# A graph network on Trainium2: the second GIN layer's last product in plain fp32, the next tile's sums first, the norm once per two tiles

## The chip, the cores and the metric

The kernel runs on one core of a Trainium2 chip. The time is device microseconds of one execution. Three executions of the kernel before took 4238.19, 4244.61 and 4243.48 us, the median being 4243.48.

## The reference

There are 100000 nodes with 128 features and 50000 edges (`src`, `dst`, sorted by `dst`). Two residual blocks follow each other. The first is a pair of GIN layers, the second a pair of GCN layers. What matters here is the second GIN layer:

```python
h = relu(layernorm(x))
agg = segment_sum(h[src], dst); h = h + agg          # GIN layer 1
h = relu(relu(h @ W1a + b1a) @ W1b + b1b)            # 128 -> 256 -> 256
agg = segment_sum(h[src], dst); h = h + agg          # GIN layer 2
x = x + (relu(h @ W2a + b2a) @ W2b + b2b)            # 256 -> 256 -> 128
h = relu(layernorm(x))                               # input of the GCN block
```

## The kernel before

The nodes are cut into 196 tiles (`S`) of 512 (`R`): 128 partitions with T = 4 nodes each. The program runs in stages one behind the other: `prepare` (lists, weights, degrees), `gin_first`, `gin_second`, and `gcn` twice. The `general_pass` between them does work only for inputs whose edges don't fit the windows. Each stage is a software pipeline: every engine runs its own loop over tiles (`run_pipeline`, which calls `step(s, p)` with p = s modulo the number of buffers), and the order inside a step is written by hand, with semaphores between the engines. Each engine runs its instructions strictly in that order. `hold` is a wait of the queues of SP and GpSimd.

In `gin_second`, tile s takes this path. SP loads the tile's own rows of `h1` (512 KB, `own`). GpSimd copies 3 x 128 source indices (`ix`) and issues three indirect gathers of rows of 256 floats (`gat`); the edges of a tile lie in W = 3 windows. ScalarE rounds the gathered rows to `gat_hi` (L1301), and GpSimd forms the rest `gat_lo` (L1224). VectorE builds a one-hot matrix `hot` for each window (L1237). TensorE transposes the own rows into PSUM `psT` (L1364) and adds the gathered rows by products with `hot` (L1368): then `psT` holds h + agg with the features on the partitions. The products with weights are made to fp32 precision out of three fp32r products, lo by hi, hi by lo and hi by hi (the helper `product`, L47 to L49). For that ScalarE rounds `psT` to `ht_hi` (L1316) and VectorE forms `ht_lo` (L1276). `psA` (L1348, L47 to L49) is the hidden layer, two halves of 128 features by 512 nodes, its bias added by a product of ones. ScalarE makes `at_hi` (L1310), VectorE `at_lo` (L1269). `psC` (six products of 512 columns) is the layer's output with the features on the partitions; ScalarE evicts it with its bias to `bt` (L1296), and TensorE transposes it back to nodes on partitions, `psB` (L1377). VectorE adds the residual x, `xs` (L1284), and takes the statistics of the layer norm (L1243). Eight operations on 128x4 numbers (L1245 to L1263) and a square root on ScalarE (`dev`, L1304) give scale and shift, with which ScalarE normalises (`hn`, L1320). SP stores `xs` and `hn`.

The steps are skewed: in step s TensorE does `psA` of tile s, the sums `psT` of tile s+1, `psB` of s-2 and `psC` of s-1, in this order; VectorE does the small operations of s-3, `hot` of s+2, `at_lo` of s, `ht_lo` of s+1, `xs` of s-2. Nearly all tiles have two buffers.

In `prepare`, ScalarE's queue loads biases (`brow`) and weights (`w_all`), VectorE splits the biases into three bf16 rows (L468 to L476), ScalarE and VectorE split all weights into hi and lo. The stage `gcn` multiplies its sums with weights in plain fp32: `psZ` (L1540), four products per tile of 128x128 with 128 columns.

## Time and profile before

| what | us |
|---|---|
| median of three executions | 4243.48 |
| the profiled execution | 4236.8 |
| its span, first to last instruction | 4234.8 |
| TensorE busy | 3882.6 (92%) |
| VectorE busy | 3564.6 (84%) |
| GpSimd busy | 2553.4 (60%) |
| ScalarE busy | 2378.1 (56%) |

Times are microseconds unless marked ns. The engines are PE (TensorE's products), PEld (its weight loads), DVE (VectorE), ACT (ScalarE), POOL (GpSimd) and SP (the queue that issues DMAs). "Busy" is the union of an engine's instructions; products overlap, so the start of the next one tells more of their cost than a duration does. A queue marked SPq, ACTq or POOLq only issues transfers. Names have the stage ahead: `b_` is `gin_second`, `a_` `gin_first`, `c_` `gcn`.

### The profile page before, as it was taken

The numbers are of one execution on the slowest core, as the hardware profiler recorded it, in microseconds if no ns is written. First come the engines' busy times: TensorE is split into PE (matmuls) and PEld (weight loads), VectorE is DVE, ScalarE is ACT, GpSimd is POOL, SyncE is SP. The second block draws the span as 40 slices with busy tenths as digits, with TensorE's granted clock in tenths as the row PEclk, the third lists the DMA queues.
The fourth block names the chain that finished last, engine by engine and source line by source line (L and its number), as shares of the span: only waits on it lengthen the run. The fifth ranks groups of instructions, "written<-read, shape, count | busy, mean of one in ns | idle before, by whom it ended". The sixth has DMA issues, their size and how long they took to land. (4 is left out here: it accounts for less than half of the span.)

```text
span 4234.8 us, 105817 instructions
## 1 busy us (share of the span) xinstructions
PE 3882.6 (92%) x25348; PEld 3260.5 (77%) x25348; DVE 3564.6 (84%) x12046; ACT 2378.1 (56%) x5695; POOL 2553.4 (60%) x2803
## 2 busy tenths in 40 slices
PE   2899999999999899999999999997989987988888
PEld 2788888888888677777777777776777776777777
DVE  6899999999999699999999999997566655888877
ACT  0566666666666566666666666665555555222222
POOL 4444444444444566666666666664777776777776
PEclk9999999999999999999999999999999999999999
DMA  1344444444444576766767667665777776999998
GB/s 29 125 154 149 152 149 149 149 153 150 152 149 150 164 217 222 222 219 222 220 217 224 220 216 224 220 216 187 212 220 218 220 216 198 295 291 292 294 292 272
DMA packets 391763, 851.04 MB, mean 201 GB/s; under 512 B 70240, under 2 KB 71654, under 8 KB 391684
## 3 DMA queue, kind: packets, MB, share of 16 engines
q1 hardware_dynamic: 310664, 667.95, 45.5%
q0 software_dynamic: 79360, 181.48, 18.1%
q10 hardware_dynamic: 1692, 1.06, 0.1%
q8 instruction: 21, 0.34, 0.0%
q14 instruction: 26, 0.21, 0.0%
HBM read 542.09 MB, written 308.51 MB: 201 GB/s over the span
## 5 line engine op out<-in xcount | busy, mean ns | idle before, releaser
L1455 POOL DMA_INDIRECT c_gat<-g_rows,c_ix x980 | 953.7, 973 | 344.4 <-issue 263.0
L1477 DVE SCALAR_TENSOR_TENSOR c_v<-c_psZ,rsdeg,bg_sb 128x128 f32<-128x128 f32 x1568 | 441.3, 344 | 371.3 <-PE c_psZ L1540 360.1
L1217 POOL DMA_INDIRECT b_gat<-h,b_ix x588 | 563.9, 959 | 278.9 <-POOL b_ix L1214 153.3
L1004 POOL DMA_INDIRECT a_xg<-in_x_dram,a_ix x588 | 559.3, 951 | 278.3 <-POOL a_ix L1001 153.3
L1532 PE MATMUL c_psT<-c_hot,c_gat 128*128 128x364 f32 (+5 forms) x2352 | 609.6, 394 | 0.0
L1504 ACT ACTIVATE c_sums<-c_psT 128x512 f32<-128x512 f32 x392 | 234.1, 597 | 650.3 <-PE c_psT L1532 650.3
L1087 ACT ACTIVATE a_xn<-a_xg,a_nmr,a_rstd 128x128 f32<-128x128 f32 x784 | 323.5, 483 | 366.4 <-DVE a_rstd L1050 366.4
L1532 PEld LDWEIGHTS c_psT<-c_hot,c_gat 128*128 128x128 f32 x2352 | 414.6, 190 | 131.6 <-issue 74.4
L47 PE MATMUL a_psB<-w_hi,a_at_lo 128*128 128x256 f32 x1568 | 505.8, 323 | 0.0
L1224 POOL TENSOR_TENSOR b_gat_lo<-b_gat,b_gat_hi 128x768 fp32r<-128x768 f32 x196 | 360.9, 1841 | 221.7 <-ACT b_gat_hi L1301 221.2
L48 PE MATMUL a_psB<-w_lo,a_at_hi 128*128 128x256 f32 x1568 | 438.1, 279 | 0.0
L49 PE MATMUL a_psB<-w_hi,a_at_hi 128*128 128x256 f32 x1568 | 436.2, 278 | 0.0
L1540 PE MATMUL c_psZ<-wg,c_sums 128*128 128x128 f32 x3136 | 415.0, 275 | 0.0
L1540 PEld LDWEIGHTS c_psZ<-wg,c_sums 128*128 128x128 f32 x3136 | 395.6, 191 | 2.6
L1526 PE MATMUL c_psT<-ident,c_own 128*128 128x128 f32 x1568 | 245.8, 280 | 161.3 <-DMA c_gat<-g_rows,c_ix 145.9
L47 PE MATMUL b_psA<-b_ht_hi,w_lo 128*128 128x512 f32 x784 | 383.3, 489 | 0.5 <-DVE b_ht_lo L1276 0.5
L1468 DVE TENSOR_SCALAR c_hot<-iota,key_c 128x364 f32<-128x364 f16 (+3 forms) x980 | 340.7, 398 | 11.3 <-PEq L745 11.3
L1320 ACT ACTIVATE b_hn<-b_xs,b_shift,b_scale 128x128 f32<-128x128 f32 x784 | 342.8, 492 | 2.2 <-DVE b_shift L1263 2.1
L1304 ACT ACTIVATE b_dev<-b_var,eps 128x4 f32<-128x4 f32 x196 | 58.3, 297 | 506.9 <-DVE b_var L1252 506.9
L1018 DVE BATCH_NORM_STATS2 a_st<-a_xg 128x6 f32<-128x128 f32 x1372 | 283.9, 278 | 69.5 <-DMA a_xg<-in_x_dram,a_ix 69.1
L1526 PEld LDWEIGHTS c_psT<-ident,c_own 128*128 128x128 f32 x1568 | 170.5, 142 | 205.5 <-issue 163.4
L49 PE MATMUL b_psA<-b_ht_hi,w_hi 128*128 128x512 f32 x784 | 309.3, 394 | 0.0
(179 smaller groups left out, 10717.7 us busy)
## 6 DMA issues: line engine op xcount, KB each, us to landing
h<-a_hout SPq DMA_DIRECT2D x196, 512.0 KB, 2.9
b_own<-h SPq DMA_DIRECT2D x196, 512.0 KB, 4.1
c_own<-g_rows SPq DMA_DIRECT2D x392, 256.0 KB
x<-b_xs SPq DMA_DIRECT2D x196, 256.0 KB, 2.4
g_rows<-b_hn SPq DMA_DIRECT2D x196, 256.0 KB
g_rows<-c_res SPq DMA_DIRECT2D x196, 256.0 KB
c_xs<-x SPq DMA_DIRECT2D x196, 256.0 KB
a_xg<-in_x_dram SPq DMA_DIRECT2D x195, 256.0 KB, 3.6
```

Source lines behind the costliest of these rows:

```text
L47: nc.tensor.matmul(acc, lo, moving_hi, start=start, stop=False)
L48: nc.tensor.matmul(acc, hi, moving_lo, start=False, stop=False)
L49: return nc.tensor.matmul(acc, hi, moving_hi, start=False, stop=stop)
L1004: pool.indirect_dma_start(xg[:, q, T + w, :], None, x, bass.IndirectOffsetOnAxis(ap=ix[:, q, w:w + 1], axis=0)).then_inc(gath_loaded[q], 16)
L1217: pool.indirect_dma_start(gat[:, q, w, :], None, h1, bass.IndirectOffsetOnAxis(ap=ix[:, q, w:w + 1], axis=0)).then_inc(gath_loaded[q], 16)
L1224: pool.tensor_tensor(gat_lo[:, p, :, :], gat[:, p, :, :], f32(gat_hi[:, p, :, :]), ALU.subtract).then_inc(gath_lo, 1)
L1320: ins = nc.scalar.activation(hn[:, q, t, :], xs[:, q, t, :], ACT.Relu, bias=shift[:, q, t:t + 1], scale=scale[:, q, t:t + 1])
L1455: pool.indirect_dma_start(gat[:, p // 2, k, :], None, g, bass.IndirectOffsetOnAxis(ap=ix[:, here, w:w + 1], axis=0)).then_inc(gath_loaded[ ...
L1477: ins = nc.vector.scalar_tensor_tensor(out=v[:, p, t, :], in0=psZ[p][:, t * D:(t + 1) * D], scalar=c["rsdeg"][:, ds(s * T + t, 1)], in1=bi ...
L1526: nc.tensor.matmul(psT[q][:, t * P:(t + 1) * P], own[:, r1, t, :], c["ident"][:, :], is_transpose=True, start=t == 0, stop=False)
L1532: ins = nc.tensor.matmul(windows(psT[q][:, :])[:, :, lo:hi], gat[:, r1 // 2, k, :], hot[:, r1 // 2, :, at:at + hi - lo], start=False, stop ...
L1540: ins = nc.tensor.matmul(psZ[p][:, t * D:(t + 1) * D], sums[:, p, t * P:(t + 1) * P], weights, start=t == 0, stop=t == T - 1)
```

## The change

In `gin_second`, `psC` is now made with the nodes on the partitions: the hidden layer `act_f` (evicted once by ScalarE with its bias, in full fp32) is the stationary operand, and `w2b` in plain fp32 the moving one, eight products of 128 columns, after one product of ones with four copies of the bias b2b. `at_hi`, `at_lo`, `bt` and `psB` are gone, and so are the bias products of `psA`. `psC` has two banks. TensorE's order is now the sums of s+1, `psA` of s, `psC` of s-1. `gat` and `ix` have four buffers; GpSimd issues the gathers five tiles ahead and does nothing else, and VectorE makes `gat_lo`. The statistics stand behind `xs` in the same step, and the small operations and the square root are done once for two tiles. The normalise and the store of `hn` come one step later. Three more bias rows are loaded in `prepare`.

```diff
-for _name, _k, _n in (("w1a", 1, DH), ("w1b", 2, DH), ("w2a", 2, DH), ("w2b", 2, D)):
+for _name, _k, _n in (("w1a", 1, DH), ("w1b", 2, DH), ("w2a", 2, DH)):
...
-for _name, _n in (("b1b", DH), ("b1a", DH), ("b2a", DH)):
+for _name, _n in (("b1b", DH), ("b1a", DH), ("b2b", D), ("b2b_2", D), ("b2b_3", D), ("b2b_4", D)):
...
-                    (c["b2b"][:, :], given["b2b"].rearrange("(p o) -> p o", o=1)),
+                    (c["w2b"][:, :, :], given["w2b"].rearrange("(k p) n -> p k n", p=P)),
+                    (c["b2a"][:, 0:1], given["b2a"][0:P].rearrange("(p o) -> p o", o=1)),
+                    (c["b2a"][:, 1:2], given["b2a"][P:DH].rearrange("(p o) -> p o", o=1)),
...
-        gat = sb("gat", [P, 2, W, DH])
+        K = 4
+        gat = sb("gat", [P, K, W, DH])
         gat_hi, gat_lo = sb("gat_hi", [P, 2, W, DH], F32R), sb("gat_lo", [P, 2, W, DH], F32R)
-        ix = sb("ix", [P, 2, W], I32)
...
         ht_hi, ht_lo = sb("ht_hi", [P, 2, 2, R], F32R), sb("ht_lo", [P, 2, 2, R], F32R)
-        at_hi, at_lo = sb("at_hi", [P, 2, 2, R], F32R), sb("at_lo", [P, 2, 2, R], F32R)
-        bt = sb("bt", [P, 2, R])
+        act_f = sb("act_f", [P, 2, 2, R])
...
         psA = [ps("psA0"), ps("psA1")]
-        psC, psB = ps("psC"), ps("psB")
...
-                            hold(sp, normed, s - 2, c["sp_passed"])
-                            sp.dma_start(node_rows(g1, s - 3, D), flat(hn[:, q, :, :])).then_inc(g_stored[q], 16)
-                    run_pipeline(sp, sh, step, -3, S + 2)
+                        if live(s - 4):
+                            hold(sp, normed, s - 3, c["sp_passed"])
+                            sp.dma_start(node_rows(g1, s - 4, D), flat(hn[:, p, :, :])).then_inc(g_stored[p], 16)
+                    run_pipeline(sp, sh, step, -3, S + 3)
...
-                    if live(s + 3):
+                    r = (p + 5) % K
+                    if live(s + 5):
                         if live(s + 1):
                             hold(pool, gath_lo, s + 2, c["pool_passed"])
-                        pool.tensor_copy(ix[:, q, :], c["idx"][:, ds((s + 3) * W, W)]).then_inc(ix_ready, 1)
-                        hold(pool, ix_ready, s + 4, c["pool_passed"])
+                        pool.tensor_copy(ix[:, r, :], c["idx"][:, ds((s + 5) * W, W)]).then_inc(ix_ready, 1)
+                        hold(pool, ix_ready, s + 6, c["pool_passed"])
                         for w in range(W):
-                            pool.indirect_dma_start(gat[:, q, w, :], None, h1,
-                                                    bass.IndirectOffsetOnAxis(ap=ix[:, q, w:w + 1], axis=0)
-                                                    ).then_inc(gath_loaded[q], 16)
-                    if live(s + 2):
-                        hold(pool, gath_hi, s + 3, c["pool_passed"])
-                        if live(s):
-                            hold(pool, t_done, (s + 1) * 2, c["pool_passed"])
-                        pool.tensor_tensor(gat_lo[:, p, :, :], gat[:, p, :, :], f32(gat_hi[:, p, :, :]),
-                                           ALU.subtract).then_inc(gath_lo, 1)
-                run_pipeline(pool, sh, step, -3, S)
+                            pool.indirect_dma_start(gat[:, r, w, :], None, h1,
+                                                    bass.IndirectOffsetOnAxis(ap=ix[:, r, w:w + 1], axis=0)
+                                                    ).then_inc(gath_loaded[r], 16)
+                run_pipeline(pool, sh, step, -5, S, K)
...
-                    if live(s - 3):
-                        n = s - 3
-                        for t in range(T):
-                            nc.vector.bn_stats(st[:, q, t, :], xs[:, q, t, :]).then_inc(small_done, 1)
-                        dve.wait_ge(small_done, n * 10 + 4)
...
+                    if p == 0 and live(s - 4):
+                        n = s - 4
+                        dve.wait_ge(small_done, n * 7 + 8)
+                        nc.vector.tensor_tensor(mdif[:, :, :], st[:, :, :, 1], st[:, :, :, 4], ALU.subtract).then_inc(small_done, 1)
...
+                        dve.wait_ge(small_done, n * 7 + 12)
+                        nc.vector.scalar_tensor_tensor(out=var[:, :, :], in0=vsum[:, :, :], scalar=1.0 / D, in1=msq[:, :, :],
+                                                       op0=ALU.mult, op1=ALU.add).then_inc(var_ready, 2)
                     one_hot(0)
+                    one_hot(1)
+                    if p == 0 and live(s - 4):
+                        dve.wait_ge(dev_ready, n + 2)
...
-                    one_hot(1)
-                    if live(s):
-                        for m in range(2):
-                            dve.wait_ge(a_hi, s * 2 + (m + 1))
-                            nc.vector.scalar_tensor_tensor(out=at_lo[:, p, m, :], in0=psA[m][:, :], scalar=0.0,
-                                                           in1=f32(at_hi[:, p, m, :]), op0=ALU.max,
-                                                           op1=ALU.subtract).then_inc(a_lo, 1)
+                        dve.wait_ge(small_done, n * 7 + 14)
...
                     one_hot(2)
                     if live(s + 1):
...
+                    if live(s + 2):
+                        dve.wait_ge(gath_hi, s + 3)
+                        nc.vector.tensor_tensor(gat_lo[:, p, :, :], gat[:, r, :, :], f32(gat_hi[:, p, :, :]),
+                                                ALU.subtract).then_inc(gath_lo, 1)
                     if live(s - 2):
-                        dve.wait_ge(b_done, s - 1)
+                        dve.wait_ge(c_done, s - 1)
                         dve.wait_ge(x_loaded[p], count_of(s - 2, p))
...
-                        nc.vector.tensor_tensor(flat(xs[:, p, :, :]), psB[:, :], flat(xr[:, p, :, :]), ALU.add).then_inc(x_ready, 1)
+                        nc.vector.tensor_tensor(flat(xs[:, p, :, :]), psC[p][:, :], flat(xr[:, p, :, :]), ALU.add).then_inc(x_ready, 1)
                         dve.wait_ge(x_ready, s - 1)
-                run_pipeline(dve, sh, step, -2, S + 2)
+                        for t in range(T):
+                            nc.vector.bn_stats(st[:, p, t, :], xs[:, p, t, :]).then_inc(small_done, 1)
+                run_pipeline(dve, sh, step, -2, S + 2, K)
...
-                    if live(s - 2):
-                        act.wait_ge(c_done, s - 1)
-                        if live(s - 4):
-                            act.wait_ge(b_done, s - 3)
-                        nc.scalar.activation(bt[:, p, :], psC[:, :], ACT.Identity, bias=c["b2b"][:, :]).then_inc(bt_ready, 1)
...
-                    if live(s - 3):
+                        nc.scalar.activation(gat_hi[:, p, :, :], gat[:, r, :, :], ACT.Copy).then_inc(gath_hi, 1)
+                    if p == 0 and live(s - 4):
                         act.wait_ge(var_ready, s - 2)
...
+                        nc.scalar.activation(dev[:, :, :], var[:, :, :], ACT.Sqrt, bias=c["eps"][:, :]).then_inc(dev_ready, 2)
+
+                    def hidden(m):
                         act.wait_ge(a_done, s * 2 + (m + 1))
                         if live(s - 2) and m == 0:
                             act.wait_ge(c_done, s - 1)
-                        nc.scalar.activation(at_hi[:, p, m, :], psA[m][:, :], ACT.Relu).then_inc(a_hi, 1)
+                        nc.scalar.activation(act_f[:, p, m, :], psA[m][:, :], ACT.Relu,
+                                             bias=c["b2a"][:, m:m + 1]).then_inc(a_full, 1)
...
-                    if live(s):
-                        hidden_hi(0)
-                    if live(s):
-                        hidden_hi(1)
-                    if live(s - 3):
-                        act.wait_ge(scale_ready, s - 2)
-                        if live(s - 5):
-                            act.wait_ge(g_stored[q], count_of(s - 5, q))
-                        normalise((0, 1))
                     if live(s + 1):
                         sums_hi(0)
                         sums_hi(1)
-                    if live(s - 3):
+                    if live(s - 4):
+                        act.wait_ge(scale_ready, s - 3)
+                        if live(s - 6):
+                            act.wait_ge(g_stored[p], count_of(s - 6, p))
+                        normalise((0, 1))
+                    if live(s):
+                        hidden(0)
+                    if live(s - 4):
                         normalise((2, 3)).then_inc(normed, 1)
-                run_pipeline(act, sh, step, -2, S + 2)
+                    if live(s):
+                        hidden(1)
+                run_pipeline(act, sh, step, -2, S + 3, K)
...
-                    if live(s):
-                        pe.wait_ge(t_lo, s * 2 + 1)
-                        for m in range(2):
-                            if live(s - 1):
-                                pe.wait_ge(a_lo, (s - 1) * 2 + (m + 1))
-                            nc.tensor.matmul(psA[m][:, :], bias_parts(c, "b2a", m * P, (m + 1) * P), c["ones3"][:, :],
-                                             start=True, stop=False)
-                            for k in range(2):
-                                if m == 0 and k == 1:
-                                    pe.wait_ge(t_lo, (s + 1) * 2)
-                                ins = product(nc, psA[m][:, :], *weight(c, "w2a", k, m * P, (m + 1) * P),
-                                              ht_hi[:, p, k, :], ht_lo[:, p, k, :], False, k == 1)
-                            ins.then_inc(a_done, 1)
...
-                    if live(s - 2):
-                        pe.wait_ge(bt_ready, s - 1)
+                    if live(s):
+                        pe.wait_ge(t_lo, s * 2 + 1)
+                        for m in range(2):
+                            if live(s - 1):
+                                pe.wait_ge(a_full, (s - 1) * 2 + (m + 1))
+                            for k in range(2):
+                                if m == 0 and k == 1:
+                                    pe.wait_ge(t_lo, (s + 1) * 2)
+                                ins = product(nc, psA[m][:, :], *weight(c, "w2a", k, m * P, (m + 1) * P),
+                                              ht_hi[:, p, k, :], ht_lo[:, p, k, :], k == 0, k == 1)
+                            ins.then_inc(a_done, 1)
+                    if live(s - 1):
+                        pe.wait_ge(a_full, s * 2)
                         if live(s - 3):
                             pe.wait_ge(x_ready, s - 2)
+                        nc.tensor.matmul(psC[q][:, :], c["ones3"][:, 0:P],
+                                         c["bias3"][:, BIAS_AT["b2b"]:BIAS_AT["b2b"] + T * D], start=True, stop=False)
                         for t in range(T):
-                            ins = nc.tensor.matmul(psB[:, t * P:(t + 1) * P], bt[:, p, t * P:(t + 1) * P], c["ident"][:, :],
-                                                   is_transpose=True, start=t == 0, stop=t == T - 1)
-                        ins.then_inc(b_done, 1)
-                    if live(s - 1):
-                        pe.wait_ge(a_lo, s * 2)
-                        if live(s - 2):
-                            pe.wait_ge(bt_ready, s - 1)
-                        for k in range(2):
-                            ins = product(nc, psC[:, :], *weight(c, "w2b", k), at_hi[:, q, k, :], at_lo[:, q, k, :],
-                                          k == 0, k == 1)
+                            for k in range(2):
+                                ins = nc.tensor.matmul(psC[q][:, t * D:(t + 1) * D], act_f[:, q, k, t * P:(t + 1) * P],
+                                                       c["w2b"][:, k, :], start=False, stop=t == T - 1 and k == 1)
                         ins.then_inc(c_done, 1)
                 run_pipeline(pe, sh, step, -1, S + 1)
```

## Rows read from the trace of the kernel before

**Rows 1.** Windows of second GIN and last GCN stage: PE, PEld, DVE, ACT, POOL, clock, DMA.
```profile
2000.00:2200.00 200.00, 190.65 (x1140) 154.43 (x1140) 186.91 (x519) 130.63 (x285) 126.86 (x130) 1.00 0.70 218
...
3800.00:4000.00 200.00, 177.62 (x1116) 148.77 (x1115) 161.70 (x464) 47.44 (x124) 152.96 (x155) 1.00 0.93 295
```

**Rows 2.** Waits of TensorE and VectorE, 1440 to 2900: us in total, times, longest.
```profile
PE b_psA L1348 <- DVE b_ht_lo L1276: 65.9, 184, 0.5
...
DVE b_st L1243 <- DVE b_xs L1284: 35.5, 93, 0.4
```

**Rows 3.** Instructions of tile b_psA: ns minimum/median/maximum, first and last start.
```profile
L1348 PE MATMUL b_psA<-ones,bias x392: 387/389/393, 1427.8 to 2935.9; 128*128 128x512 bf16 x196
```

**Rows 4.** Timeline of the drain, where gathers have ended: start, us, instruction.
```profile
2927.05 0.39 PE L1348 MATMUL b_psA<-ones,bias 128*128 128x512 bf16 x1
...
2928.67 0.39 PE L1348 MATMUL b_psA<-ones,bias 128*128 128x512 bf16 x1
...
2929.13 0.17 DVE L1245 TENSOR_TENSOR b_mdif<-b_st 128x4 f32<-128x4 f32 x1
...
2930.28 0.60 PE L1364 MATMUL b_psT<-ident,b_own 128*128 128x128 f32 x4
...
2932.43 0.61 PE L1377 MATMUL b_psB<-ident,b_bt 128*128 128x128 f32 x4
...
2932.80 0.48 PE L47 MATMUL b_psC<-b_at_hi,w_lo 128*128 128x512 f32 x1
...
2933.12 0.40 PE L48 MATMUL b_psC<-b_at_lo,w_hi 128*128 128x512 f32 x1
...
2934.28 0.39 PE L1348 MATMUL b_psA<-ones,bias 128*128 128x512 bf16 x1
```

**Rows 5.** Groups of instructions, 1440 to 2900: count, busy, mean ns, idle before.
```profile
L1224 POOL TENSOR_TENSOR b_gat_lo<-b_gat,b_gat_hi 128x768 fp32r<-128x768 f32 x190 | 349.9, 1841 | 213.2 <-ACT b_gat_hi L1301 212.8
...
L1245 DVE TENSOR_TENSOR b_mdif<-b_st 128x4 f32<-128x4 f32 x188 | 278.0, 1479 | 6.5
L1276 DVE TENSOR_TENSOR b_ht_lo<-b_psT,b_ht_hi 128x512 fp32r<-128x512 f32 x378 | 242.2, 681 | 1.0 <-ACT b_ht_hi L1316 0.9
...
L1316 ACT ACTIVATE b_ht_hi<-b_psT 128x512 fp32r<-128x512 f32 x378 | 203.6, 593 | 2.0 <-PE b_psT L1368 1.9
```

**Rows 6.** Timeline of one tile in the steady state, from 2000 us.
```profile
2000.33 1.83 POOL L1224 TENSOR_TENSOR b_gat_lo<-b_gat,b_gat_hi 128x768 fp32r<-128x768 f32 x1 [1.17 <-ACT b_gat_hi L1301]
...
2000.68 1.51 DVE L1245 TENSOR_TENSOR b_mdif<-b_st 128x4 f32<-128x4 f32 x1
...
2002.42 0.18 POOL L1214 COPY b_ix<-idx 128x3 int32 x1 [0.26 <-POOL b_gat_lo L1224]
...
2003.85 1.28 DVE L1269 SCALAR_TENSOR_TENSOR b_at_lo<-b_psA,b_at_hi 128x512 fp32r<-128x512 f32 x2
...
2005.95 0.95 POOL L1217 DMA_INDIRECT b_gat<-h,b_ix  x1 [0.30 <-issue]
```

**Rows 7.** TensorE's timeline in a GCN stage, from 3308 us.
```profile
3308.47 1.07 PE L1540 MATMUL c_psZ<-wg,c_sums 128*128 128x128 f32 x8
3309.42 0.63 PE L1526 MATMUL c_psT<-ident,c_own 128*128 128x128 f32 x4
```

**Rows 8.** Timeline of prepare: splits on VectorE and gathers issued by GpSimd.
```profile
15.80 0.95 DVE L470 TENSOR_TENSOR bres<-brow,bpart 1x768 f32<-1x768 f32 x1
...
28.44 1.23 DVE L481 TENSOR_TENSOR less<-near,base 98x1024 f32<-98x1024 int32 x1 [9.22 <-DMA near<-targets,row_i]
...
31.53 1.74 DVE L493 TENSOR_TENSOR w_lo<-w_all,w_hi 128x1536 fp32r<-128x1536 f32 x1
32.67 1.45 POOL L332 DMA_INDIRECT run<-targets,start_i  x1 [0.30 <-issue]
```

**Rows 9.** Timeline of the stage's end, after 2943 us.
```profile
2948.47 1.65 ACT L1320 ACTIVATE b_hn<-b_xs,b_shift,b_scale 128x128 f32<-128x128 f32 x4 [0.64 <-DVE b_shift L1263]
```

**Rows 10.** DMA issues of the page: KB each, median us from issue to landing.
```profile
b_own<-h SPq DMA_DIRECT2D x196, 512.0 KB, 4.1
```

More of the change, by code:

```diff
@@ L167, in graph_kernel @@
             "wg": sb("wg", [P, 2, D]),
-            "b2b": sb("b2b_sb", [P, 1]),
+            "b2a": sb("b2a_sb", [P, 2]),
+            "w2b": sb("w2b_sb", [P, 2, D]),
             "bg1": sb("bg1_sb", [P, D]),
@@ L1163, in gin_second @@
         psA = [ps("psA0"), ps("psA1")]
-        psC, psB = ps("psC"), ps("psB")
+        psC = [ps("psC0"), ps("psC1")]
         own_loaded = [sem("own_loaded0"), sem("own_loaded1")]
-        gath_loaded = [sem("gath_loaded0"), sem("gath_loaded1")]
+        gath_loaded = [sem(f"gath_loaded{i}") for i in range(K)]
         x_loaded = [sem("x_loaded0"), sem("x_loaded1")]
@@ L1230, in step @@
                 def step(s, p):
-                    q = 1 - p
+                    r, p, q = (p + 2) % K, p % 2, (p + 1) % 2
                     def one_hot(w):
@@ L1239, in one_hot @@
                                                     ALU.is_equal).then_inc(hot_ready, 1)
-                    if live(s - 3):
-                        n = s - 3
-                        for t in range(T):
-                            nc.vector.bn_stats(st[:, q, t, :], xs[:, q, t, :]).then_inc(small_done, 1)
-                        dve.wait_ge(small_done, n * 10 + 4)
-                        nc.vector.tensor_tensor(mdif[:, q, :], st[:, q, :, 1], st[:, q, :, 4], ALU.subtract).then_inc(small_done, 1)
-                        nc.vector.tensor_tensor(vsum[:, q, :], st[:, q, :, 2], st[:, q, :, 5], ALU.add).then_inc(small_done, 1)
-                        nc.vector.tensor_tensor(msum[:, q, :], st[:, q, :, 1], st[:, q, :, 4], ALU.add).then_inc(small_done, 1)
-                        dve.wait_ge(small_done, n * 10 + 5)
-                        nc.vector.scalar_tensor_tensor(out=msq[:, q, :], in0=mdif[:, q, :], scalar=0.25, in1=mdif[:, q, :],
+                    if p == 0 and live(s - 4):
+                        n = s - 4
+                        dve.wait_ge(small_done, n * 7 + 8)
+                        nc.vector.tensor_tensor(mdif[:, :, :], st[:, :, :, 1], st[:, :, :, 4], ALU.subtract).then_inc(small_done, 1)
+                        nc.vector.tensor_tensor(vsum[:, :, :], st[:, :, :, 2], st[:, :, :, 5], ALU.add).then_inc(small_done, 1)
+                        nc.vector.tensor_tensor(msum[:, :, :], st[:, :, :, 1], st[:, :, :, 4], ALU.add).then_inc(small_done, 1)
+                        dve.wait_ge(small_done, n * 7 + 9)
+                        nc.vector.scalar_tensor_tensor(out=msq[:, :, :], in0=mdif[:, :, :], scalar=0.25, in1=mdif[:, :, :],
@@ L1250, in step @@
                                                        op0=ALU.mult, op1=ALU.mult).then_inc(small_done, 1)
-                        dve.wait_ge(small_done, n * 10 + 8)
-                        nc.vector.scalar_tensor_tensor(out=var[:, q, :], in0=vsum[:, q, :], scalar=1.0 / D, in1=msq[:, q, :],
-                                                       op0=ALU.mult, op1=ALU.add).then_inc(var_ready, 1)
+                        dve.wait_ge(small_done, n * 7 + 12)
+                        nc.vector.scalar_tensor_tensor(out=var[:, :, :], in0=vsum[:, :, :], scalar=1.0 / D, in1=msq[:, :, :],
+                                                       op0=ALU.mult, op1=ALU.add).then_inc(var_ready, 2)
@@ L1254, in step @@
                     one_hot(0)
-                    if live(s - 3):
-                        dve.wait_ge(dev_ready, n + 1)
-                        nc.vector.reciprocal(rstd[:, q, :], dev[:, q, :]).then_inc(small_done, 1)
-                        dve.wait_ge(small_done, n * 10 + 9)
-                        nc.vector.tensor_tensor(scale[:, q, :], rstd[:, q, :], c["rsdeg"][:, ds(n * T, T)],
-                                                ALU.mult).then_inc(small_done, 1)
-                        dve.wait_ge(small_done, n * 10 + 10)
-                        nc.vector.scalar_tensor_tensor(out=shift[:, q, :], in0=msum[:, q, :], scalar=-0.5, in1=scale[:, q, :],
-                                                       op0=ALU.mult, op1=ALU.mult).then_inc(scale_ready, 1)
@@ new lines, in step @@
+                    if p == 0 and live(s - 4):
+                        dve.wait_ge(dev_ready, n + 2)
+                        if live(s - 6):
+                            dve.wait_ge(normed, s - 4)
+                        nc.vector.reciprocal(rstd[:, :, :], dev[:, :, :]).then_inc(small_done, 1)
+                        dve.wait_ge(small_done, n * 7 + 13)
+                        nc.vector.tensor_tensor(flat(scale[:, :, :]), flat(rstd[:, :, :]), c["rsdeg"][:, ds(n * T, 2 * T)],
+                                                ALU.mult).then_inc(small_done, 1)
+                        dve.wait_ge(small_done, n * 7 + 14)
+                        nc.vector.scalar_tensor_tensor(out=shift[:, :, :], in0=msum[:, :, :], scalar=-0.5, in1=scale[:, :, :],
+                                                       op0=ALU.mult, op1=ALU.mult).then_inc(scale_ready, 2)
@@ L1319, in normalise @@
                         for t in rows:
-                            ins = nc.scalar.activation(hn[:, q, t, :], xs[:, q, t, :], ACT.Relu,
-                                                       bias=shift[:, q, t:t + 1], scale=scale[:, q, t:t + 1])
-                        return ins
-                    if live(s):
-                        hidden_hi(0)
-                    if live(s):
-                        hidden_hi(1)
-                    if live(s - 3):
-                        act.wait_ge(scale_ready, s - 2)
-                        if live(s - 5):
-                            act.wait_ge(g_stored[q], count_of(s - 5, q))
-                        normalise((0, 1))
+                            ins = nc.scalar.activation(hn[:, p, t, :], xs[:, p, t, :], ACT.Relu,
+                                                       bias=shift[:, p, t:t + 1], scale=scale[:, p, t:t + 1])
+                        return ins
                     if live(s + 1):
```

20 lines of the change are left out of this document (8 added, 12 removed).

## The prediction

> **What bounds the kernel now.** I read in this order: the busy time by windows (which stage, and how full each engine is in it), the waits of that stage, its groups of instructions, one tile of its timeline, and the drain at its end. The change touches one stage, the second GIN layer, and a few loads in `prepare`. The windows [rows 1] show the stage's steady state: of 200 us TensorE is busy 190.65 and VectorE 186.91, ScalarE 130.63 and GpSimd 126.86, at the full granted clock of 1.00 (2.4 GHz), with the DMA engines at a share of 0.70 and 218 GB/s. Two engines are nearly full, so I ask which one waits for the other. The waits [rows 2] answer: the only wait of TensorE is that of b_psA for VectorE's b_ht_lo, 184 times in 1460 us, and VectorE's own longest is half of that, for its own b_xs. The length of a tile follows from the row of the 392 bias products of b_psA [rows 3]: two per tile, first at 1427.8, last at 2935.9. The second one of tile 195 starts 1.62 us after the first one, as 2927.05 to 2928.67 does in [rows 4], so 195 tiles take 2935.9 - 1.6 - 1427.8 = 1506.5 us, 7.725 us each.
>
> The drain [rows 4] tells what TensorE alone would need. There GpSimd has no more gathered rows to subtract and the engine hardly waits: from the bias product at 2927.05 to the one at 2934.28 is 7.23 us, made of b_psA to 2930.28 (3.23), the sums b_psT to 2932.43 (2.15), the transposes back b_psB to 2932.80 (0.37) and b_psC to 2934.28 (1.48). So 7.725 - 7.23 = 0.49 us per tile is waiting for VectorE, whose own 186.91 / 200 x 7.725 = 7.22 us is busy time in one in-order queue. Part of that is not work: b_mdif is a 128x4 operation that takes 0.17 us in the drain [rows 4], but 1479 ns in the mean before it [rows 5]. The timeline [rows 6] shows why: b_mdif begins while GpSimd's b_gat_lo runs (2000.33 + 1.83 = 2002.16) and ends with it (2000.68 + 1.51 = 2002.19). That is 1.31 us of VectorE per tile, held by another engine.
>
> **The change, TensorE.** Starts are what counts here, since matmuls overlap. Products of 512 columns come every 0.23 (b_psC's second at 2933.12 to its end at 2934.28 is five steps [rows 4]); the first one behind 128-column work takes 0.32 (2932.80 to 2933.12). Each half of b_psA, 1.61 us from 2928.67 to 2930.28, is six such products and a bias product. Without bias products b_psA is one by 0.32 and eleven by 0.23, so 2.84 instead of 3.23. The sums stay 2.15. b_psB (0.37) goes. b_psC was 6 products of 512 columns (1.48); it becomes one bias product of 512 columns (0.23) and 8 plain fp32 products of 128x128 by 128 columns. This last form is in the trace: c_psZ in the GCN stages [rows 7] has the same shape and type, and 8 of them start at 3308.47 with the next work at 3309.42, so 0.95. The new tile is 2.15 + 2.84 + 0.23 + 0.95 = 6.17 us.
>
> Here a rule speaks against the change. Row first: 0.95 us for 8 products is 0.119 each, about half of the 0.23 that one 512-column product takes [rows 4, 7]. The Trainium skill, FP8 and Floating Point Precision, TensorE Precision Notes, says that true fp32 goes through the array in four passes; 128 columns in four passes would be 512 column passes. By the rule the tile would be 0.89 us longer, by the row it is as above; the row has the same shape, so the row is taken, and the rule stands below as a rival.
>
> **VectorE.** From its 7.22: the two b_at_lo go (1.28, as two stand in rows 6); the 1.31 of held b_mdif goes, as GpSimd subtracts no more; the chain of eight small operations (about 0.17 each [rows 4, 5], 1.3 with its gaps) is done once for two tiles, 0.65 less; the subtraction of 768 gathered columns comes over from GpSimd. That operation isn't in VectorE's trace at this size. Bounds: the two-input subtraction of 768 columns in one partition, 0.95, and 128x1536 to fp32r, 1.74, half of it 0.87 [rows 8]; from below it can't be under b_ht_lo's 0.68 for 512 columns [rows 5]; from above GpSimd's 1841 ns. I take 0.95. New sum 7.22 - 1.28 - 1.31 - 0.65 + 0.95 = 4.93 us per tile, 5.6 in a tile with the norm's chain and 4.3 in the other. It is below 6.17, so VectorE stops being what ends last, and the 0.49 of TensorE goes.
>
> **ScalarE** loses b_bt and half of b_dev, and adds nothing: it stays under 130.63 / 200 x 7.725 = 5.05. **GpSimd** loses b_gat_lo; a tile is the index copy and three gathers, 2002.42 to 2005.95 + 0.95, 4.5 us [rows 6], and it waits only for VectorE's subtraction of a tile four earlier in its buffers, so the gathers run up to three tiles ahead.
>
> **Waits that are added or moved.** TensorE now does the sums of tile s+1 first, then b_psA of s, then the last product of s-1. Its sums of s+1 wait for b_ht_lo of tile s, made from sums of one step before; between stand 2.84 + 1.18 = 4.0 us of TensorE's own work, and the path is two b_ht_hi (about 0.6 each [rows 5]) and two b_ht_lo (0.68 each), the second b_ht_lo about 2 us after the sums end: 2 us of slack. b_psA waits for the eviction of the tile before, with b_psC's 1.18 and the sums' 2.15 between (3.3 us, two evictions of 0.58 and a normalise half of 0.9). b_psC has two banks and waits for an add of two steps before. VectorE's subtraction of s+2 stands behind b_ht_lo and is needed a whole step later. VectorE's b_xs waits for the normalise of two tiles before, which ScalarE finishes behind its first eviction of the step, about 5 us into TensorE's step; behind it stand only b_st and the next step's chain, and about 2 us are left before the next b_ht_lo is late. On SP's queue the store of g moves one step later, behind the same x store; the own rows are asked for when the sums end, some 10 us before use, and landed in 4.1 us [rows 10]. If any cover fails, TensorE waits for the amount missing in each tile, 0.1 us being 20 us.
>
> **DMA.** The same bytes in less time: 218 GB/s x 7.725 = 1.68 MB per tile, over 6.17 us 273 GB/s, at a share of 0.70 x 7.725 / 6.17 = 0.88. The last stage already runs at 295 GB/s and 0.93 [rows 1], so this fits, with little left.
>
> **Prepare.** Three more bias rows and one net load on ScalarE's queue, five splits on VectorE a third longer (5 x 0.25 at most), and a weight table of 1280 instead of 1536 columns. VectorE then sits idle for 9.22 us before `less` [rows 8] and GpSimd's gathers set that stretch, so nothing; without the cover +1.3 us.
>
> **Start and end of the stage.** From the last b_psA products to the last normalise now stands b_psC, b_bt, b_psB, b_xs and the chain, 2937.4 to 2950.1 [rows 3, 9]: 12.7 us. After: b_psC 1.2, b_xs 0.9, b_st 1.3, the chain 1.6 and two tiles' normalise of 1.65, some 8.3, estimated from the same rows. I count 4 us.
>
> **Sum.** 195 x (7.725 - 6.17) = 303, plus 4: 307 us. The profiled execution took 4236.8, so 3930; the median of the runs shown lies 6.7 above that, so 3936. I say 3935.
>
> **The rivals.**
> The DMA engines bind first. For: 0.88 is near the highest share seen. Against: 0.93 held in the last stage. If this mix of gathers, loads and stores keeps to 250 GB/s, a tile is 1.68 / 250 = 6.7 us: 200 us saved, 4040. Chance 0.12.
>
> A wait of the old size comes back on TensorE at the sums (b_ht_lo or the subtraction late in tiles with the chain): 6.17 + 0.49 = 6.66, 208 + 4 saved, 4031. For: the chain's tile has 5.6 us of VectorE and two round trips to ScalarE; against: the slacks above. Chance 0.11.
>
> Four column passes: 8 products by 0.23 are 1.84 instead of 0.95, the tile 7.06, 130 + 4 saved, 4110. Against: c_psZ. Chance 0.03. The rule of the Trainium skill weighed above is this case.
>
> The TensorE time saved comes back entirely as wait, and nothing moves: 4243. It would need VectorE at 7.7 against a sum of 4.9. Chance 0.03.
>
> Slower: VectorE's subtraction and the chain's two-input operations read two operands in SBUF, and could be held by GpSimd's gather issues, as b_mdif is held by b_gat_lo now. The most is GpSimd's whole work, 3 x 0.96 + 0.18 = 3.06 per tile: VectorE 4.93 + 3.06 = 8.0 and, with the 0.5 that its queue now loses between instructions, 8.5, which is 0.8 x 195 = 150 us slower, 4390. It decides from 7.725 on. Against: in `prepare` the 1536-column subtraction at 31.53 took 1.74 beside gathers, and the gather was the one held (1.45 instead of 0.95) [rows 8]. Chance 0.05. The Trainium skill, SBUF — State Buffer, has the shared port pair as an exclusive lock that whichever engine starts first keeps for the whole instruction; for VectorE with two SBUF inputs against a GpSimd operation that reads SBUF. That agrees with b_mdif's row, and would let either engine be the one held.
>
> **How the numbers follow.** Chances: forecast 0.66, its own range 3895 to 3980 (b_psC's 8 products from 0.89 to 1.2, stalls up to 0.15); the others as given. The range 3890 to 4040 takes in the forecast, most of the returning wait and half of the DMA case, and leaves out about 0.19. A measurement of this kernel can tell 0.2% from no change, 8.5 us. Faster 0.92, within 0.03, slower 0.05.
>
> **What would show it.** Right: about 6.2 us between b_psA groups; TensorE above 97% busy in the stage, no wait on b_ht_lo; b_mdif at 0.17; VectorE near 80%; 270 to 280 GB/s; c products of 128 columns every 0.12. Wrong: a wait of TensorE's sums for own rows or b_gat_lo (DMA or order), a gat_lo on VectorE well over 1 us (held), or products every 0.23.

## The result

The changed kernel took 4105.71 us (four executions, 4103.18 to 4106.66) against 4242.67 before (four executions by now): a ratio of 0.9678, 95% interval 0.9661 to 0.9694. It is faster by 137 us, where 307 were forecast, and it lies above the range of 3890 to 4040. The profiled execution took 4105.62, its span 4103.8.

The windows of the second GIN stage, columns as in [rows 1]:

```profile
2000.00:2200.00 200.00, 200.00 (x1404) 178.63 (x1403) 143.34 (x427) 139.47 (x271) 87.45 (x115) 1.00 0.79 243
```

TensorE is busy all 200 us, so there is no wait of the kind of [rows 2] left, and VectorE has fallen from 186.91 to 143.34. The first and last of b_psA's `L47` products give the length of a tile (four stand in each tile, and the last one starts nine products, 2.1 us, behind the first of its own tile):

```profile
L47 PE MATMUL b_psA<-b_ht_hi,w_lo x784: 392/399/708, 1437.0 to 2800.9; 128*128 128x512 f32 x196
```

That is (2800.9 - 2.1 - 1437.0) / 195 = 6.98 us where 6.17 was forecast and [rows 3] gave 7.725. One tile of TensorE's timeline, 7.00 us, says where the 0.81 are:

```profile
2000.40 0.60 PE L1342 MATMUL b_psT<-ident,b_own 128*128 128x128 f32 x4
...
2002.55 0.43 PE L47 MATMUL b_psA<-b_ht_hi,w_lo 128*128 128x512 f32 x1
...
2005.39 0.39 PE L1365 MATMUL b_psC<-bias,ones 128*128 128x512 bf16 x1
...
2005.62 1.95 PE L1369 MATMUL b_psC<-w2b_sb,b_act_f 128*128 128x128 f32 x16
...
2007.40 0.60 PE L1342 MATMUL b_psT<-ident,b_own 128*128 128x128 f32 x4
```

The sums take 2.15, b_psA 2.84 and the bias product 0.23, each as forecast. The last product takes 1.78 instead of 0.95, and the count at the end of its row is why: sixteen instructions, where the code writes eight products. A plain fp32 product shows as two instructions here. The groups on the profile's page say so of both stages, of after

```profile
L1369 PE MATMUL b_psC<-w2b_sb,b_act_f 128*128 128x128 f32 x3136 | 381.7, 275 | 0.0
```

and of before:

```profile
L1540 PE MATMUL c_psZ<-wg,c_sums 128*128 128x128 f32 x3136 | 415.0, 275 | 0.0
```

b_psC has 196 x 8 = 1568 products in the code and 3136 instructions; c_psZ, in two stages, has 2 x 196 x 4 = 1568 and 3136 as well. The "8 of them" of [rows 7] were the four products of one tile.

### The profile page after: what moved, and what is told of

Read it like the earlier page. It is cut to its first block and busy times, and to the rows that moved or that the text cites. A ratio compares the mean times of both kernels' runs of the same rounds, so it can differ in the third digit from the quotient of the medians.

```text
span 4103.8 us, 104414 instructions
## 1 busy us (share of the span) xinstructions
PE 3813.1 (93%) x26328; PEld 3316.9 (81%) x26328; DVE 3145.2 (77%) x11066; ACT 2342.9 (57%) x5401; POOL 2196.5 (54%) x2607
## 5 line engine op out<-in xcount | busy, mean ns | idle before, releaser
L47 PE MATMUL a_psB<-w_hi,a_at_lo 128*128 128x256 f32 x1568 | 505.8, 323 | 0.0
L1265 DVE TENSOR_TENSOR b_ht_lo<-b_psT,b_ht_hi 128x512 fp32r<-128x512 f32 x392 | 269.5, 688 | 184.2 <-ACT b_ht_hi L1307 178.7
L1307 ACT ACTIVATE b_ht_hi<-b_psT 128x512 fp32r<-128x512 f32 x392 | 234.7, 599 | 277.6 <-PE b_psT L1346 277.5
L1369 PEld LDWEIGHTS b_psC<-w2b_sb,b_act_f 128*128 128x128 f32 x3136 | 383.0, 192 | 5.1
L1369 PE MATMUL b_psC<-w2b_sb,b_act_f 128*128 128x128 f32 x3136 | 381.7, 275 | 0.0
```

The lines of the kernel that those rows point to most:

```text
L47: nc.tensor.matmul(acc, lo, moving_hi, start=start, stop=False)
L1369: ins = nc.tensor.matmul(psC[q][:, t * D:(t + 1) * D], act_f[:, q, k, t * P:(t + 1) * P], c["w2b"][:, k, :], start=False, stop=t == T - 1 ...
```

## The experiments

Each ratio is to the kernel before, measured beside the run on the same chip: 4239.65 us for the first four runs, 4233.97 for the next four, 4230.16 for the last two. A tile's length is worked out from the `L47` row as above.

**Half of the products.** The changed kernel, with half of the last product's sum left out:

```diff
-                            for k in range(2):
+                            for k in range(1):
```

> The last product over 128 of its 256 features only, so four plain fp32 products per tile instead of eight (half of the sum is left out); all else as changed. Theory (a plain fp32 product is two array instructions of 0.111 us, and TensorE sets the tile): 8 instructions of 0.111 fewer, 0.89 us per tile, a tile of 6.1, 174 us less than the changed kernel's 4106: 3932, with TensorE still at about 100% busy. Rival 1 (the DMA engines are full at 243 GB/s and a share of 0.79): no gain, 4100. Rival 2 (VectorE's order or its wait for the normalise comes in at once): a tile of 6.5 to 6.8 and 4010 to 4070.

Measured: 3926.61, ratio 0.9263 (0.9247 to 0.9278).

```profile
L1369 PE MATMUL b_psC<-w2b_sb,b_act_f x1568: 270/275/275, 1443.8 to 2628.9; 128*128 128x128 f32 x196
...
L47 PE MATMUL b_psA<-b_ht_hi,w_lo x784: 392/399/708, 1435.1 to 2626.0; 128*128 128x512 f32 x196
```

```profile
2000.00:2200.00 200.00, 198.91 (x1331) 175.53 (x1346) 165.97 (x491) 157.63 (x311) 100.59 (x132) 1.00 0.86 279
```

Four products are 1568 / 196 = 8 instructions, and the tile is (2626.0 - 2.1 - 1435.1) / 195 = 6.10 us, 0.88 less. TensorE stays full, so both rivals fall: at about the tile length that I had forecast, the DMA engines deliver 279 GB/s at a share of 0.86 (273 and 0.88 were worked out), and no wait comes back.

**Half of the columns.** The changed kernel, with half of the last product's columns left out:

```diff
-                                ins = nc.tensor.matmul(psC[q][:, t * D:(t + 1) * D], act_f[...],
-                                                       c["w2b"][:, k, :], ...)
+                                ins = nc.tensor.matmul(psC[q][:, t * D:t * D + D // 2], act_f[...],
+                                                       c["w2b"][:, k, 0:D // 2], ...)
```

> All eight plain fp32 products, each with 64 moving columns instead of 128 (half of the output columns get only their bias). Theory (two columns' time per column and instruction: 128 columns are 0.107 us): 16 instructions by about 0.055 fewer, 0.89 us per tile, 3932. Rival (what spaces the instructions at 0.111 us is the load of 128x128 fp32 weights, as the 128-column transposes too come every 0.09 to 0.11): at most 0.02 us less for each, 4050 to 4106.

Measured: 4092.85, ratio 0.9652 (0.9636 to 0.9669). TensorE's timeline:

```profile
2006.40 0.39 PE L1365 MATMUL b_psC<-bias,ones 128*128 128x512 bf16 x1
2006.63 1.89 PE L1369 MATMUL b_psC<-w2b_sb,b_act_f 128*128 128x64 f32 x16
```

The sixteen still take 1.89 instead of 1.95, which is the shorter last one: they still come every 0.11 us with 64 columns. So at these widths it isn't the moving columns that space them; this part of the theory fell. Each instruction has its own weight load in the trace, 192 ns long, so that two overlap at this spacing; whether that load or another cost per instruction sets the 0.11 isn't told apart.

The Trainium skill, FP8 and Floating Point Precision, TensorE Precision Notes, counts four passes for true fp32. Its price, 0.23 us for a product by the rows of before, is what was measured (2 x 0.111). That half of the columns costs as much differs from passes over columns, and there the measurement decides.

**The rest of the change without the new product.** The three fp32r products, at_lo on VectorE, bt, psB and the bias products of b_psA put back into the changed schedule:

```diff
+                    if live(s):
+                        for m in range(2):
+                            dve.wait_ge(a_hi, s * 2 + (m + 1))
+                            nc.vector.scalar_tensor_tensor(out=at_lo[:, p, m, :], in0=psA[m][:, :], ...).then_inc(a_lo, 1)
                     if live(s - 2):
-                        dve.wait_ge(c_done, s - 1)
+                        dve.wait_ge(b_done, s - 1)
...
```

> The last product and b_psA as before the change (three fp32r products, at_lo on VectorE, transposes back, bias products in b_psA), but the rest of the change kept: sums of the next tile first, four gather buffers, gat_lo on VectorE, statistics in the same step, norm per two tiles. Theory (TensorE's own work is then 7.23 us per tile, as in the drain of before, and VectorE at 4.93 + 1.28 = 6.2 is no longer late): 195 x (7.725 - 7.23) = 97 less, 6 to 10 given back at the start: 4152 to 4160. Rival (the gain of the change lies in the new product, and the relief of VectorE gives nothing): 4235 to 4245.

Measured: 4152.61, ratio 0.9797 (0.9781 to 0.9814), as the theory has it. Windows and b_psA:

```profile
2000.00:2200.00 200.00, 200.00 (x1199) 168.06 (x1211) 173.32 (x462) 146.47 (x290) 84.01 (x111) 1.00 0.73 235
```

```profile
L47 PE MATMUL b_psA<-b_ht_hi,w_lo x784: 388/490/882, 1434.8 to 2847.6; 128*128 128x512 f32 x196
```

TensorE is full again, at (2847.6 - 2.3 - 1434.8) / 195 = 7.23 us, the length that the drain of [rows 4] gave (the last of four products stands 2.3 us behind the first here). The wait of 0.49 us is gone without the new product.

**The new product without the rest.** Against the kernel before, ScalarE's part of the edit:

```diff
-                            nc.scalar.activation(at_hi[:, p, m, :], psA[m][:, :], ACT.Relu).then_inc(a_hi, 1)
+                            nc.scalar.activation(act_f[:, p, m, :], psA[m][:, :], ACT.Relu,
+                                                 bias=c["b2a"][:, m:m + 1]).then_inc(a_full, 1)
...
-                    if live(s - 2):
-                        act.wait_ge(c_done, s - 1)
...
-                        nc.scalar.activation(bt[:, p, :], psC[:, :], ACT.Identity, bias=c["b2b"][:, :]).then_inc(bt_ready, 1)
```

> The new last product alone (plain fp32, nodes on partitions, no transposes back, no bias products in b_psA, no at_lo), in the schedule of before: gat_lo on GpSimd, two gather buffers, hidden layer before the sums, norm in every tile. Theory (VectorE loses 1.28 of 7.22 us and so stops being late, TensorE's work is 7.0): 195 x 0.72 = 140 less than 4243, 4103, the same as with the whole change, so the other parts are worth nothing beside it. Rival (the held b_mdif keeps b_ht_lo late, the 0.49 us of waiting stays): a tile of 7.5, 4197.

Measured: 4162.64, ratio 0.9823 (0.9806 to 0.9839), between theory and rival.

```profile
L47 PE MATMUL b_psA<-b_ht_hi,w_lo x784: 387/394/617, 1429.9 to 2865.2; 128*128 128x512 f32 x196
```

```profile
2000.00:2600.00 600.00, 584.46 (x3952) 523.69 (x3993) 456.72 (x1463) 382.54 (x818) 399.73 (x408) 1.00 0.73 231
```

The tile is (2865.2 - 2.1 - 1429.9) / 195 = 7.35, with 7.0 of TensorE's own work. Its timeline shows who is late:

```profile
2004.79 1.00 DVE L1246 TENSOR_TENSOR b_mdif<-b_st 128x4 f32<-128x4 f32 x1
...
2006.25 0.30 ACT L1294 ACTIVATE b_dev<-b_var,eps 128x4 f32<-128x4 f32 x1 [2.68 <-DVE b_var L1253]
...
2006.46 1.25 ACT L1300 ACTIVATE b_act_f<-b_psA,b2a_sb 128x512 f32<-128x512 f32 x2
...
2007.60 0.87 ACT L1311 ACTIVATE b_hn<-b_xs,b_shift,b_scale 128x128 f32<-128x128 f32 x2
...
2008.37 1.07 ACT L1307 ACTIVATE b_ht_hi<-b_psT 128x512 fp32r<-128x512 f32 x2
```

```profile
2008.98 1.29 DVE L1271 TENSOR_TENSOR b_ht_lo<-b_psT,b_ht_hi 128x512 fp32r<-128x512 f32 x2 [1.23 <-ACT b_ht_hi L1307]
```

ScalarE sits idle for 2.68 us until b_var, does b_dev, two evictions and half a normalise, and only then b_ht_hi; VectorE now waits 1.23 us for it, and TensorE for b_ht_lo. Two causes were possible: the hold of b_mdif, or the order. The next two runs were made to take them apart.

**Product and order.** As e4, with TensorE's sums ahead of the hidden layer and ScalarE's rounding of them (`sums_hi`, b_ht_hi) ahead of its evictions. ScalarE's part, against the kernel before:

```diff
+                    if live(s + 1):
+                        sums_hi(0)
+                        sums_hi(1)
...
+                    if live(s):
+                        hidden_hi(0)
```

> The new product alone (e4) plus the new order: TensorE does the next tile's sums before the hidden layer, ScalarE rounds them before it evicts. gat_lo stays on GpSimd and the norm in every tile. Theory A (in e4 the late one is b_ht_lo, queued on ScalarE behind b_dev, two evictions and a normalise; with the sums first it has 4 us of cover): a tile of 7.0, 4105 to 4112 with the later start. Theory B (b_mdif held by GpSimd's b_gat_lo is the cause, whatever the order): no better than e4, 4155 to 4165.

Measured: 4085.07, ratio 0.9646 (0.9632 to 0.9661).

```profile
L47 PE MATMUL b_psA<-b_ht_hi,w_lo x784: 392/392/481, 1427.2 to 2784.5; 128*128 128x512 f32 x196
```

```profile
2000.00:2600.00 600.00, 597.08 (x4179) 538.34 (x4221) 528.14 (x1556) 425.06 (x863) 429.69 (x431) 1.00 0.80 245
```

```profile
L1261 DVE TENSOR_TENSOR b_scale<-b_rstd,rsdeg 128x4 f32<-128x4 f32 x158 | 256.4, 1623 | 22.6
```

The tile is (2784.5 - 2.1 - 1427.2) / 195 = 6.95, TensorE's own work, as in theory A, and from 1500 to 2600 no wait of TensorE shows. The time is 20 us below the range of A: the chip is 9 us faster, and no later start shows (1427.2, against 1427.9 before). The new order is enough, although VectorE is still held: b_scale takes 1623 ns, about as much as b_mdif in [rows 5], and VectorE is busy 528.14 / 600 x 6.95 = 6.1 us per tile, more than the 5.6 of e4.

**Product and gat_lo on VectorE.**

```diff
-                        pool.tensor_tensor(gat_lo[:, p, :, :], gat[:, p, :, :], f32(gat_hi[:, p, :, :]),
-                                           ALU.subtract).then_inc(gath_lo, 1)
...
+                        nc.vector.tensor_tensor(gat_lo[:, p, :, :], gat[:, p, :, :], f32(gat_hi[:, p, :, :]),
+                                                ALU.subtract).then_inc(gath_lo, 1)
```

> The new product alone (e4) plus gat_lo on VectorE, in the order of before, with two gather buffers and the norm in every tile. Theory A (the order is what matters): VectorE has 0.95 more in its queue, but b_ht_lo stands ahead of it; at most half of the 57 us is gained, 4130 to 4165. Theory B (b_mdif's hold, 1.0 us in e4, delays b_var, with it b_dev, the evictions and b_ht_hi): the hold goes, a tile of 7.0, 4100 to 4106.

Measured: 4144.25, ratio 0.9785 (0.9770 to 0.9800), in the range of theory A.

```profile
L47 PE MATMUL b_psA<-b_ht_hi,w_lo x784: 387/394/585, 1423.0 to 2846.9; 128*128 128x512 f32 x196
```

```profile
2000.00:2600.00 600.00, 588.22 (x3992) 528.65 (x4032) 453.16 (x1568) 389.24 (x823) 251.59 (x330) 1.00 0.74 233
```

The tile is (2846.9 - 2.1 - 1423.0) / 195 = 7.29. b_mdif is no longer held (166 ns), and VectorE waits for b_ht_hi as before. Waits from 1500 to 2600, as in [rows 2], first of e4, then of e7:

```profile
ACT b_dev L1294 <- DVE b_var L1253: 400.2, 149, 3.0
DVE b_ht_lo L1271 <- ACT b_ht_hi L1307: 185.0, 150, 1.2
```

```profile
ACT b_gat_hi L1289 <- DMA b_gat<-h,b_ix: 375.9, 151, 3.1
DVE b_ht_lo L1265 <- ACT b_ht_hi L1305: 180.9, 151, 1.2
ACT b_dev L1292 <- DVE b_var L1247: 10.7, 35, 0.5
```

But e7 doesn't settle the question alone. ScalarE's 2.7 us per tile of waiting for b_var are gone, and 2.5 us of waiting for gathered rows stand at the same place in its queue: with two gather buffers the gathers can start only after VectorE's late b_gat_lo. So b_ht_hi is late again, through another instruction ahead of it. Shown is that the order removes the wait (e6); whether an end of the hold would, in the old order and without late gathers, stays open. TensorE's and ScalarE's order changed together, so which of the two does it isn't told apart.

**The bias off TensorE.**

```diff
-                        nc.tensor.matmul(psC[q][:, :], c["ones3"][:, 0:P],
-                                         c["bias3"][:, BIAS_AT["b2b"]:BIAS_AT["b2b"] + T * D], start=True, stop=False)
...
+                        hold(pool, x_loaded[q], count_of(s - 1, q), c["pool_passed"])
+                        pool.tensor_tensor(xr[:, q, :, :], xr[:, q, :, :],
+                                           c["b2b"][:, :].unsqueeze(1).to_broadcast([P, T, D]),
+                                           ALU.add).then_inc(x_biased, 1)
```

> The changed kernel without the bias product of b_psC: GpSimd adds b2b to the residual rows ahead of VectorE's add, and prepare splits 512 bias columns instead of 1024. Theory (TensorE sets the tile, it is 100% busy): the bias product's 0.23 us go, a tile of 6.75, 195 x 0.23 = 45, and 2 us in prepare, whose splits hold GpSimd's gathers: 4058. Rival (GpSimd's add of 512 columns takes 1.3 us, its loop and the hold between it and VectorE's two-input operations become the bound): 4100 to 4130.

Measured: 4047.72, ratio 0.9563 (0.9550 to 0.9576): 0.0115 under the change, 49 us, and faster than both kernels. 4058 was expected, from the times of a chip 9 us slower. In `prepare` half of the bias columns are left to split.

```profile
L47 PE MATMUL b_psA<-b_ht_hi,w_lo x784: 396/399/708, 1428.1 to 2746.4; 128*128 128x512 f32 x196
```

The tile is (2746.4 - 2.1 - 1428.1) / 195 = 6.75, as forecast, which is 45 of the 49 us.

```profile
2000.00:2600.00 600.00, 600.00 (x4257) 552.26 (x4255) 499.80 (x1330) 432.08 (x842) 391.24 (x444) 1.00 0.81 252
```

TensorE is still full with GpSimd at 391 of 600 and VectorE at 500, so GpSimd's add sets nothing.

**The first tile's order.**

```diff
+                    if isinstance(s, int) and s == 0:
+                        hidden_layer()
+                        sums()
```

> As e5, and in step 0 alone TensorE does the first tile's hidden layer ahead of the second tile's sums, as before the change. Theory (the first b_psA stands 5.8 us later against the end of the stage before, since it waits behind sums that wait for VectorE): 2 to 5 us less than e5, 4053 to 4056. Rival (the later sums cost the same again): as e5.

Measured: 4045.97, ratio 0.9559 (0.9546 to 0.9572), beside e5 on one chip.

```profile
L47 PE MATMUL b_psA<-b_ht_hi,w_lo x784: 392/399/698, 1420.7 to 2744.0; 128*128 128x512 f32 x196
```

The first b_psA moved from 1428.1 to 1420.7, but only 1.7 us of the 7.4 are left in the time, less than the runs differ among themselves. The rival is the better reading, that the later sums cost the same again: from first to last b_psA it is 1323.3 us instead of 1318.3.

**The change and product with order on one chip.** No edit; e9 is the changed kernel, e10 is e6.

> The changed kernel itself, beside e10 on one chip, since the two calls before ran on chips whose unchanged first GIN stage differs by 6 us. Theory (order and product give the whole steady gain; gathers five ahead, gat_lo on VectorE and the norm per two tiles cost a later start and end): 0.3% slower than e10, ratio to before 0.966 to 0.969. Rival (the difference was the chip): the same ratio as e10.

> e6 once more, on the chip of e9. Theory: ratio to before 0.964 to 0.966, 8 to 14 us under e9. Rival: the ratio of e9.

Measured: 4092.90 (4091.73 to 4098.52) and 4082.01 (4081.00 to 4087.21), ratios 0.9678 (0.9664 to 0.9691) and 0.9652 (0.9638 to 0.9665). The intervals of the ratios just touch, the executions don't overlap: 11 us, for which gathers five ahead, gat_lo on VectorE, the statistics' place and the norm per two tiles are answerable together.

```profile
L47 PE MATMUL b_psA<-b_ht_hi,w_lo x784: 392/399/648, 1428.0 to 2791.8; 128*128 128x512 f32 x196
...
L1452 DVE TENSOR_SCALAR c_hot<-iota,key_c x980: 316/401/645, 2810.4 to 4080.7; 128x364 f32<-128x364 f16 x196
```

```profile
L47 PE MATMUL b_psA<-b_ht_hi,w_lo x784: 391/392/481, 1427.3 to 2784.7; 128*128 128x512 f32 x196
...
L1452 DVE TENSOR_SCALAR c_hot<-iota,key_c x980: 316/401/653, 2799.5 to 4070.5; 128x364 f32<-128x364 f16 x196
```

The first pair is e9. From the last b_psA to the next stage's first c_hot it needs 18.6 us, e10 14.8; the stretch between the two b_psA is 1363.8 against 1357.4. These 6.4 us are steady, as 180 tiles from the middle of the stage show, 721 products in a window of each:

```profile
L47 PE MATMUL b_psA<-b_ht_hi,w_lo x721: 392/399/433, 1496.2 to 2756.8; 128*128 128x512 f32 x181
```

```profile
L47 PE MATMUL b_psA<-b_ht_hi,w_lo x721: 391/392/437, 1495.9 to 2749.9; 128*128 128x512 f32 x181
```

That is 7.003 us per tile against 6.967. Why TensorE's work is 0.036 longer in e9 stays open.

## Why the prediction was wrong

**Which rival it was.** The kernel comes out where the rival of four column passes was priced: 4110 was worked out, 4106 came. It had a chance of 0.03. Its price per product was right; that the totals are so close is in part luck, as its tile of 7.06 is 0.08 too long, 16 us, and the start and end came out worse by about as much. Passes over columns aren't shown either: in e2 half of the columns cost nearly the same.

**The step that failed** is the 0.95 us for "8 plain fp32 products", taken from [rows 7]. The shape and the type were right, the number was not: eight instructions are four products. It is 0.83 us in the timeline's tile of after, and 0.81 in the mean of 195, whose first and last are shorter: 195 x 0.81 = 158 us, by far the most of the 175 us between the forecast for the profiled execution, 3930, and 4105.6. What spoke against it was at hand: four products per tile in the code, and twice as many instructions in c_psZ's row. The rule that spoke against the row should have sent me to that count. "Products every 0.23" was named as a sign of being wrong, and it came: 1.78 / 8 = 0.22.

**TensorE otherwise**: 2.15, 2.84 and 0.23 came as worked out, and e1 shows that with half of the instructions the kernel is about where the forecast had it, 3927 against 3935. The eight instructions take a little less there than the 0.95 (a tile of 6.10 instead of 6.17, 14 us), which makes up for start and end.

**VectorE**: 143.34 / 200 x 6.98 = 5.00 us per tile, 4.93 forecast. The two operations that were uncertain:

```profile
L1269 DVE TENSOR_TENSOR b_gat_lo<-b_gat,b_gat_hi 128x768 fp32r<-128x768 f32 x180 | 170.7, 949 | 0.0
...
L1239 DVE TENSOR_TENSOR b_mdif<-b_st 128x8 f32<-128x8 f32 x89 | 15.5, 175 | 3.1
```

949 ns was taken as 0.95, and b_mdif is no longer held. The slower rival, VectorE held by gathers, didn't come. That the 0.49 of waiting goes was right, but my reason wasn't: I put it down to VectorE's sum falling under TensorE's. In e4 and e7 the sum has fallen too, to 456.72 / 600 x 7.35 = 5.6 and 453.16 / 600 x 7.29 = 5.5, and most of the wait stays; in e6 it is 6.1 and the wait is gone, by the order. The sum lies under TensorE's 7.0 in all three, so that alone isn't enough: the number came out right for another reason than the one I gave.

**Prepare** was costed at nothing, with the idle time before `less` as its cover (+1.3 us without it). The cover was VectorE's; the path ran through GpSimd:

```profile
16.15 1.21 DVE L473 TENSOR_TENSOR bres<-brow,bpart 1x1024 f32<-1x1024 f32 x1
16.54 1.83 POOL L328 DMA_INDIRECT near<-targets,row_i  x1 [5.14 <-DVE row_i L468]
...
29.67 1.23 DVE L484 TENSOR_TENSOR less<-near,base 98x1024 f32<-98x1024 int32 x1 [9.30 <-DMA near<-targets,row_i]
```

Two of GpSimd's gather issues take 1.8 beside the longer splits, where a free one takes 0.95, and `less` begins at 29.67 instead of 28.44 [rows 8], 1.2 us later. The first issue began at 16.54, inside the subtraction that ran from 16.15 to 17.36. The Trainium skill, SBUF — State Buffer, SBUF: two separate sides, has the shared port pair as an exclusive lock that whichever starts first keeps, for VectorE with two SBUF inputs against a GpSimd operation that reads SBUF; that fits this first issue, the hold of [rows 6] the other way round. It needn't be the whole cause: in e5 the second issue, which began after the last subtraction, took 1.39 too.

**Start and end** were to save 4 us. The first b_psA begins at 1437.0 instead of 1427.9: 1.2 from prepare, 2.2 more from the first GIN stage, and 5.8 since it now stands behind the second tile's sums. The 2.2 needn't be the change's: the code of that stage is unchanged, and in e9, the same kernel on another chip, the first b_psA begins at 1428.0. At the end the normalise of two tiles comes in one piece,

```profile
2812.20 3.18 ACT L1311 ACTIVATE b_hn<-b_xs,b_shift,b_scale 128x128 f32<-128x128 f32 x8 [0.74 <-DVE b_shift L1259]
```

3.18 us instead of the 1.65 of [rows 9], and the stretch from the last b_psA (2936.8 before, 2800.9 after) to the next stage's first c_hot is 18.6 us, 17.4 before:

```profile
L1468 DVE TENSOR_SCALAR c_hot<-iota,key_c x980: 317/402/640, 2954.2 to 4225.2; 128x364 f32<-128x364 f16 x196
```

```profile
L1452 DVE TENSOR_SCALAR c_hot<-iota,key_c x980: 317/402/627, 2819.5 to 4093.3; 128x364 f32<-128x364 f16 x196
```

Together about 10 us given back, and with the 4 not gained 14 of the 175. The rest, about 4 us, lies in the GCN stages, whose code is unchanged: 1284.3 us from the first c_hot to the end of the span, 1280.6 before.

## What to carry to other kernels

Before a duration is taken per operation, count the profile's instructions against the operations in the code: a plain fp32 product was two on TensorE, and a price read from one run of rows was off by that factor. An in-order engine that is late can be late through what stands ahead on another queue. Here the relief of the fullest engine left most of the wait (e4, e7), and putting the work that feeds the bound engine first removed it (e6); product and order together gave all of the steady gain. Once TensorE was 100% busy, taking one of its instructions away was what still shortened the tile, as the bias product shows: GpSimd took it over, and 45 us went.

## What the runs showed of the hardware

A plain fp32 product showed as two instructions (3136 for 1568 products, in after and in before). With 128x128 weights they came every 0.11 us with 128 moving columns and with 64 (e2). The DMA engines carried 279 GB/s in this mix of loads, gathers and stores at a share of 0.86, with TensorE full (e1).
